# Another order of steps in a four-image attention kernel, three fp32 and two bf16 operand slots, and gathers issued by two engines

## What was changed

`ATT_RING` goes from 3 to 2 and `REL_RING` from 2 to 3. `INTERLEAVE` is another string, four steps longer than before because `fc1` is now two steps and `qk_load` of layer 0 is no step of the chains; its loads hang on a symbol of their own, `A` to `D` (stage `sides`). The step `shift` is gone. For the first two images ScalarE issues the gathers of axis 1 and SP those of axis 0. The weights of layer 0 are loaded behind the first image's gathers, and those of layer 2 behind the second image's `rel_rows`; `b_proj0` moves to the segment loaded before.

```diff
-ATT_RING, REL_RING, HID_RING = 3, 2, 2
+ATT_RING, REL_RING, HID_RING = 2, 3, 2
+SHARED_GATHERS = 2
...
-    (None, [("rel", 2 * NPOS * 6), ("bv0", C), ("pad_mask", WS + 1)]),
-    (None, [("b_proj0", C), ("w_proj0", 2 * C), ("w_fc1_0", 2 * F)]),
+    (None, [("rel", 2 * NPOS * 6), ("bv0", C), ("pad_mask", WS + 1), ("b_proj0", C)]),
+    (None, [("w_proj0", 2 * C), ("w_fc1_0", 2 * F)]),
...
-    CHAIN += [("rel", 0, 1), ("parts", 0, 1), ("v", 0, 1), ("rel_load", 0, 1), ("qk_load", 0, 1), ("shift", 0, 1),
+    CHAIN += [("rel", 0, 1), ("parts", 0, 1), ("v", 0, 1), ("rel_load", 0, 1),
...
-              ("stats", LN_OF_MLP[_l], 1), ("ln", LN_OF_MLP[_l], 1), ("fc1", _l, 1), ("fc2", _l, 1)]
+              ("stats", LN_OF_MLP[_l], 1), ("ln", LN_OF_MLP[_l], 1), ("fc1", _l, 2), ("fc2", _l, 1)]
...
 INTERLEAVE = (
-    "aaabcabcaacbdabbbdaacababcdaaaaadbacabbabbcbbaaaaaadbbbaabccaaadcbcaacdccabcbbbabcccabbacdbbbadbcccbcddc"
...
+    "ababaddacAcbcaaabdacbcabbcaaaaaaaBbaddbdaaaaaabbbbbbaabaaabcCccdaabbbbbbaDcccaccbaabbbbdadccbababdddbdcb"
...
-    return [next(chains["abcd".index(image)]) for image in INTERLEAVE]
+    return [next(chains["abcd".index(image)]) if image in "abcd" else ("sides", 0, "ABCD".index(image), 0) for image in INTERLEAVE]
...
+        def gather(eng, u, axis):
+
+            pitch = NPOS * NH
+            for tile_, p, token, row0, rows_, cols in REL_PIECES:
+                src = rel_scratch[u, token, (axis * NM + (row0 if axis == 0 else 0)) * NH:]
+                step_r = pitch * cols + (NH if axis == 0 else 0)
+                step_c = pitch + (NH if axis == 1 else 0)
+                src = bass.AP(src.tensor, src.offset, [[step_r, rows_], [step_c, cols], [1, WS * NH]])
+                eng.dma_start(rel[u][p:p + rows_ * cols, tile_, axis * WS * NH:(axis + 1) * WS * NH], src)\
+                   .then_inc(rel_loaded[u], 16)
...
-            for n in L0_SEGMENTS:
-                load(n)
...
+                    for axis in range(1 if NTH[stage, k, u] < SHARED_GATHERS else 2):
+                        gather(sp, u, axis)
...
-                if (stage, k, u) == ("qk_load", 0, 1):
+                if (stage, NTH.get((stage, k, u))) == ("rel_load", 0):
+                    for segment in L0_SEGMENTS:
+                        load(segment)
+                if (stage, NTH.get((stage, k, u))) == ("rel_rows", 1):
                     for segment in L2_SEGMENTS:
                         load(segment)
...
-                if (stage, k) == ("qk_load", 0):
+                if stage == "sides":
...
+                if stage == "rel_load" and NTH[stage, k, u] < SHARED_GATHERS:
+                    act.wait_ge(rel_written[u], 16)
+                    gather(act, u, 1)
```

More of the change, by code:

```diff
@@ L109 @@
     ("rel", [("w_proj1", 2 * C), ("bv1", C)]),
-    ("b_proj0", [("dft", NT * 2 * MODES), ("fw1", FP * P), ("idft", 3 * N)]),
+    ("w_proj0", [("dft", NT * 2 * MODES), ("fw1", FP * P), ("idft", 3 * N)]),
 ]
@@ L153 @@
 INTERLEAVE = (
-    "aaabcabcaacbdabbbdaacababcdaaaaadbacabbabbcbbaaaaaadbbbaabccaaadcbcaacdccabcbbbabcccabbacdbbbadbcccbcddc"
-    "babcddaabbccdcabddcddcabaccdcabcdabcdacbcadadbcddbbccaddbcddadcbddcdacdadcdbbcdabaadccbbabddbaadbbadcaba"
-    "cadadacabbdccacacdacadbbbabbabbccabddadbddbcdccdbdcbcbcdacddccabddcacdddddbddcdcadbdbcdabdcdcdcdcdcbdcbd"
+    "ababaddacAcbcaaabdacbcabbcaaaaaaaBbaddbdaaaaaabbbbbbaabaaabcCccdaabbbbbbaDcccaccbaabbbbdadccbababdddbdcb"
+    "bacccccbcadddbacbccccadbcccaacdbcdcddadbcadabccdddddbdbccdaddabcaddcbdbcadcadcaaacbabcdbbabdaabaaaadabbd"
+    "cbadacdcabbbbdccbccadcbadcbbbdaabccbccbcbcacbbacdabddcdadccddbbcdacbddcdddddddcaddbcdadbdcdcdbcddcdcdcdb"
+    "dcad"
 )
@@ L173 @@
 ATTENTIONS = [_u for _s, _k, _u, _n in ORDER if (_s, _k) == ("parts", 1)]
-OPERANDS = [_u for _s, _k, _u, _n in ORDER if (_s, _k) == ("qk_load", 0)]
+OPERANDS = [_u for _s, _k, _u, _n in ORDER if _s == "sides"]
 GROUPS = [(_k, _u, ATTN_STEPS[_k][_n][1]) for _s, _k, _u, _n in ORDER if _s == "attn" and ATTN_STEPS[_k][_n][::2] == ("S", 0)]
@@ L189, in psum_uses @@
         kinds = {"ln": "s", "qk": "b", "v": "b", "rel": "bb", "rel_rows": "b", "top": "b", "top_rows": "s",
-                 "mix": "s", "proj": "b", "fc1": "bb", "fc2": "b", "hid": "s", "adapt": "b", "dft": "b",
+                 "mix": "s", "proj": "b", "fc1": "b", "fc2": "b", "hid": "s", "adapt": "b", "dft": "b",
                  "mix1": "b", "mix2": "b", "idft": "b"}.get(stage, "")
@@ L204 @@
 LAST_STEP = {step[0]: step for step in ORDER}
-TOPS = [_u for _s, _k, _u, _n in ORDER if (_s, _k) == ("top_rows", 1)]
+TOPS = [_u for _s, _k, _u, _n in ORDER if (_s, _k, _n) == ("top", 1, TOP_STEPS[1] - 1)]
 LAST_L0 = [_u for _s, _k, _u, _n in ORDER if (_s, _k) == ("fc1", 0)][-1]
@@ L556, in _ @@
                 if (stage, k, u) == ("stats", LN_L1, LAST_L0):
-                    for count in all_filled([USES["fc1", 0, u2, 0][1] for u2 in range(B)]):
+                    for count in all_filled([USES["fc1", 0, u2, 1][0] for u2 in range(B)]):
                         sp.wait_ge(*count)
@@ L767, in _ @@
                     have(pe, f"w_fc1_{k}")
[L768 to L772, removed]
+                    for count in inputs(uses[0], *USES["ln", LN_OF_MLP[k], u, 0]):
+                        pe.wait_ge(*count)
+                    for m in range(4 * n, min(4 * n + 4, FM)):
                         for kt in range(2):
-                            last = mm(tile(use)[:, m % 4 * N:(m % 4 + 1) * N], w_fc1_all[k][:, kt, m * P:(m + 1) * P],
+                            last = mm(tile(uses[0])[:, m % 4 * N:(m % 4 + 1) * N], w_fc1_all[k][:, kt, m * P:(m + 1) * P],
                                       xt_all[u][:, kt, :], start=kt == 0, stop=kt == 1)
-                        if m % 4 == 3 or m == FM - 1:
-                            last.then_inc(full[use[0]], 1)
+                    last.then_inc(full[uses[0][0]], 1)
                 if stage == "fc2":
                     have(pe, f"w_fc2_{k}")
-                    for count in inputs(uses[0], *USES["fc1", k, u, 0]):
+                    for count in inputs(uses[0], *USES["fc1", k, u, 0], *USES["fc1", k, u, 1]):
                         pe.wait_ge(*count)
@@ L795, in _ @@
                 if stage == "adapt":
-                    pe.wait_ge(hid_step, (NTH[stage, k, u] + 1) * 3)
+                    pe.wait_ge(hid_step, (NTH["hid", 0, u] + 1) * 3)
                     for count in inputs(uses[0]):
@@ L837, in _ @@
                 if stage == "idft":
-                    pe.wait_ge(z_step, (NTH[stage, k, u] + 1) * 3)
+                    pe.wait_ge(z_step, (NTH["mix2", 0, u] + 1) * 3)
                     for count in inputs(uses[0]):
@@ L938, in _ @@
                     have(act, "b_fc1")
[L939 to L943, removed]
+                    act.wait_ge(*filled(uses[0]))
+                    for m in range(4 * n, min(4 * n + 4, FM)):
+                        last = nc.scalar.activation(ft[u][:, m, :], tile(uses[0])[:, m % 4 * N:(m % 4 + 1) * N], ACT.Gelu,
                                                     bias=b_fc1[:, k, m:m + 1])
-                        if m % 4 == 3 or m == FM - 1:
-                            last.then_inc(taken[use[0]], 1)
+                    last.then_inc(taken[uses[0][0]], 1)
                 if stage == "hid":
@@ L1201, in _ @@
                     gp.memset(v[u][:, :, :, HD], 1.0).then_inc(setup_v[u], 1)
-                if stage in ("parts", "fc1"):
+                if stage in ("parts", "fc1") and n == 0:
                     norm, bias = (LN_OF_ATTN, "b_proj") if stage == "parts" else (LN_OF_MLP, "b_fc2_")
```

## What the kernel has to compute

```python
# L0: attention in windows of 14 x 14 (padded to 28 x 28), 12 heads of 16, with relative positions
win = windows(pad(layer_norm(x)))
q, k, v = split(win @ w_qkv + b_qkv)
attn = einsum('bqd,bkd->bqk', q * scale, k)
attn = attn + rel_h[..., None] + rel_w[:, :, :, None, :]     # rel_h = q . Rh, rel_w = q . Rw
x = x + unwindow(softmax(attn) @ v @ w_proj + b_proj)
x = x + gelu(layer_norm(x) @ w_fc1 + b_fc1) @ w_fc2 + b_fc2
# L1: adapter
hid = layer_norm(x) @ W1 + b1
x = x + (hid * sigmoid(1.702 * hid)) @ W2 + b2
# L2: attention over all 256 tokens, then an MLP of the same shape
h = x + softmax(q @ k.T * scale) @ v @ proj_w + proj_b
x = h + gelu(layer_norm(h) @ lin1_w + lin1_b) @ lin2_w + lin2_b
# L3: 2-d real FFT, two block-diagonal complex layers (8 blocks of 24), softshrink, inverse FFT, + x
```

## The kernel as it stood

| | before |
|---|---|
| median of three runs | 370.94 us |
| profiled execution, own time | 367.06 us |
| its span | 365.2 us |
| mean granted TensorE clock | 0.902 of full speed |
| TensorE matmuls busy | 319.5 us (87%) |
| VectorE busy | 177.6 us (49%) |
| ScalarE busy | 140.4 us (38%) |
| GpSimd busy | 39.7 us (11%) |
| costliest matmuls: fc1 (L774) | 43.0 us, x192 |
| layer-0 `top` and `attn` logits (L595, L581) | 28.7 us and 27.2 us, x192 each |
| busy share of the DMA engines in 55 to 65 us | 0.93 |

### Its profile

The page is one execution under the profiler, slowest core; times in us unless marked ns, Lnnn a source line. Parts: engine busy times, 40 slices in busy tenths (PEclk is TensorE's granted clock), DMA queues, the critical chain, the costliest instruction groups (busy, mean ns, idle before and its releaser), DMA issues. The chain is left out here.

```text
span 365.2 us, 6348 instructions
## 1 busy us (share of the span) xinstructions
PE 319.5 (87%) x2460; PEld 251.9 (69%) x2460; DVE 177.6 (49%) x439; ACT 140.4 (38%) x255; POOL 39.7 (11%) x87
## 2 busy tenths in 40 slices
PE   1877695799789989899998979798889999999996
PEld 1665574776467768778877757545566877988986
DVE  3522256423434544573664797748954731530125
ACT  3353311042203165326665325165275556244030
POOL 1252000000000210200301031001020000120000
PEclk9999969555855699999999999959999999999999
DMA  8944449200111011000071037810171000000002
GB/s 248 244 153 126 145 136 324 56 2 23 50 49 34 5 42 38 3 2 3 6 206 49 3 99 217 262 47 2 28 205 31 3 1 3 2 23 0 0 2 66
DMA packets 19575, 26.85 MB, mean 74 GB/s; under 512 B 2821, under 2 KB 15889, under 8 KB 19162
## 3 DMA queue, kind: packets, MB, share of 16 engines
q1 hardware_dynamic: 17978, 23.61, 23.3%
q10 hardware_dynamic: 1568, 2.84, 2.1%
HBM read 15.14 MB, written 8.21 MB: 64 GB/s over the span
## 5 line engine op out<-in xcount | busy, mean ns | idle before, releaser
L1083 DVE TENSOR_REDUCE top<-big 98x4 f32<-98x784 f32 (+1 forms) x48 | 51.5, 1094 | 55.5 <-PE big L595 43.3
L920 ACT ACTIVATE probs<-big 98x784 f32<-98x784 f32 (+1 forms) x48 | 43.1, 923 | 55.9 <-PE big L581 44.9
L774 PE MATMUL big<-area,par 128*128 128x256 f32 x192 | 43.0, 381 | 0.6 <-DVE top L1083 0.6
L774 PEld LDWEIGHTS big<-area,par 128*128 128x128 f32 x192 | 35.9, 190 | 7.0 <-issue 2.4
L595 PE MATMUL big<-k_side,q_side 47*98 47x196 f32 x192 | 28.7, 463 | 13.4 <-DMA q_side<-rel_turned 13.4
L595 PEld LDWEIGHTS big<-k_side,q_side 47*98 47x98 f32 x192 | 23.2, 234 | 16.7 <-issue 15.6
L1151 DVE TENSOR_TENSOR x<-big,x 128x384 f32<-128x384 f32 x20 | 11.1, 555 | 44.7 <-PE big L784 33.4
L784 PE MATMUL big<-par,area 128*128 128x192 f32 x192 | 32.8, 327 | 0.1
L1194 POOL TENSOR_TENSOR var<-mv,eps 128x2 f32<-128x2 f32 x20 | 4.1, 205 | 258.8 <-DVE mv L996 258.8
L784 PEld LDWEIGHTS big<-par,area 128*128 128x128 f32 x192 | 31.2, 189 | 0.8 <-issue 0.6
L581 PE MATMUL big<-q_side,k_side 48*98 48x196 f32 x192 | 27.2, 419 | 0.6 <-DMA q_side<-area 0.6
(11 more groups left out here) (119 smaller groups left out, 445.1 us busy)
## 6 DMA issues: line engine op xcount, KB each, us to landing
rel_scratch<-area ACTq DMA_DIRECT2D x4, 660.0 KB, 5.2
qs<-q_parts SPq DMA_DIRECT2D x4, 576.0 KB, 4.8
ks<-k_main SPq DMA_DIRECT2D x4, 384.0 KB, 5.7
par<-packed SPq DMA_DIRECT2D x1, 1440.0 KB, 5.8
q_side<-rel_turned SPq DMA_DIRECT2D x16, 84.0 KB
par<-packed SPq DMA_DIRECT2D x1, 1154.0 KB, 9.4
q_parts<-qk_part SPq DMA_DIRECT2D x4, 288.0 KB, 2.8
par<-packed SPq DMA_DIRECT2D x1, 1056.0 KB, 11.3
```

Source lines behind the costliest of these rows:

```text
L774: last = mm(tile(use)[:, m % 4 * N:(m % 4 + 1) * N], w_fc1_all[k][:, kt, m * P:(m + 1) * P], xt_all[u][:, kt, :], start=kt == 0, stop=kt == 1)
L920: nc.scalar.activation(probs[nth % 2][0:rows, kt, :, 0:cols], tile(uses[0])[0:rows, :].rearrange("p (j n) -> p j n", j=GH)[:, :, 0:cols], ...
L1083: vec.tensor_reduce(into, src, AX.X, ALU.max, negate=True).then_inc(taken[uses[0][0]], 1)
```

## Measured

The kernel now needs 8.8% less time.

The kernel after the change takes 338.93 us (median of 4 runs, 336.48 to 342.02), the kernel before 370.75 us on the same chip. The ratio is 0.9117 (95% interval 0.9057 to 0.9177): 8.8% faster, about twice of what was forecast. A ratio compares the fast runs alone, those within 1.5% of the fastest of their kernel, while a median is of all its runs. The profiled execution took 338.1 us with a span of 336.2 us, against 367.06 us and 365.2 us.

The account below looks back on a forecast made before the run. TensorE was taken to bound the kernel, its first 130 us running badly through waits and half clock. The sum was 370.9 - 8 (waits) - 10 (clock) + 3 (bf16 slot) = 356 us, 8 times in 10 between 338 and 372 us.

Parts of the forecast that it names:

- waits for the relative terms: TensorE's three layer 0 `top` waits for the DMA bringing `rel_turned` into `q_side`, 13.4 us in all; 8 us were to go.
- the missing bf16 slot: With two bf16 slots, layer 1's third image loads only after the first image's logits: 3 us added.
- Half of the clock's price: Half clock in the first 130 us costs some 20 us; fewer idle stretches were to save about 10 us.
- Issuing the gathers on two engines and moving the weights: ScalarE issues five of ten gathers for two images, weights go behind the rows; part of the 8 us gain.
- Layer 2's weights behind the second image's rows: Large weight loads, issued ahead of the second image's rows before, go behind them; no size of its own.
- A third fp32 slot: Lets the third image's operands be loaded before the first image's logits are done; no size of its own.
- ScalarE standing still for the scratch write and the issues: ScalarE waits for the scratch write to land and issues for 3.8 us, twice, mostly where it has slack.
- The 6.2 us for a layer norm: TensorE's wait for one layer norm, 6.2 us, named among the waits behind which the clock stands at half.
- The strongest way to the slower side: Layer 1's third and fourth images each wait 6 us for their slot, half clock behind both: 383 us; slower 0.17.

## Looking back

### Why the prediction was right in its direction and wrong in its size

The forecast was 356 us, some 15 us less than before; measured were 338.9 us against 370.75 us, 31.8 us less. The main cause of the outcome is the order of the steps, in particular how much other work TensorE has between an image's transposed relative terms and its first use of them. With the new order alone the kernel took 351.3 us (ratio 0.957), and with all of the DMA changes on the old order and the old slots it took 373.1 us (ratio 1.013). Of the 8.8% the order brings 4.3% by itself; the rest needs the order and one of two remedies for the first image's gathers, without which TensorE waits some 7 us for them: the gathers shared by SP and ScalarE, or layer 0's weights loaded later. With the new order and slots and neither remedy the kernel took 355.8 us (ratio 0.961).

- *The step that failed: 8 of the 13.4 us of waits for the relative terms would go, and 3 us would come back for the missing bf16 slot.* That is 5 us less idle time, and 16.8 us was measured. Both terms were mis-sized. All of the 13.4 us went, since 8.5 us of matmuls stand between the first image's transposition and its first logits where 2.9 us stood. The waits for the first gathers that came in their place are 1.8 us. The bf16 slot (one of three that hold the operands of the second attention) cost nothing: SP did hold the third image's load for 6.5 us, until the first image's last logits, as the prediction had it, but TensorE had other work and waited for no such load. With the slots put back the kernel took 336.9 us (326.4 to 343.5), beside 338.9 us. The idle time that TensorE spends ahead of the transpositions of the layer norms, with no releaser in the profile, also fell from 8.3 to 3.2 us, which the sum did not have.
- *Half of the clock's price, 10 us, would go.* Near in size: TensorE's busy time fell by 12.2 us for the same matmuls, and the mean granted clock rose from 0.902 to 0.939. The 192 matmuls of `top` in layer 0 went from 463 to 381 ns each. The price itself was more than the 20 us worked out: with both groups of weights early the same 2460 matmuls took 293.4 us, 26 us less than before the change. And the clock did not follow the idle time as the prediction has it: with the new order alone idle time fell by 11.1 us (45.7 to 34.6) and busy time only by 5.2 us (319.5 to 314.3). That the term came out near is in part luck.
- *Issuing the gathers on two engines and moving the weights would speed the rows up.* Half right. The sharing saves issue time, 8.6 us on SP alone against 4.0 us on SP beside 4.8 us on ScalarE. Its worth hangs on the weights: with both groups of weights early, the sharing takes the kernel from 355.8 us (ratio 0.961) to 327.7 us (0.888), and with them late from 340.0 to 338.9 us, nothing that can be told. With the weights early the first gathers start 9.7 us after the write to scratch that they wait for is issued, with the weights late 4.9 us, both with all gathers on SP. The Trainium skill says in "DMA: Bandwidth & Descriptors", section "Issuing engines are not separate DMA queues", that issuing on several engines saves only the sequencer's time; the traces agree, as 8.6 us became two issues side by side of 4.0 and 4.8 us.
- *Layer 2's weights behind the second image's rows would help.* No help, and probably a loss. With the old order and the weights late, the second image still waited 5.7 us (6.0 before). With the new order and these weights alone put back early, the kernel took 330.7 us (326.6 to 342.6), ratio 0.883 against 0.912, some 3% less; but with the old slots and the weights late one run also took 326.4 us, so the loss is likely and not settled. Late, they keep the DMA engines 0.95 busy as a DMA of 2.8 KB (the pad row) is on its way that the first image's outputs wait for; TensorE waits 1.4 us, and then stands at half clock from 67 to 101 us.
- *A third fp32 slot would spare the third image a wait.* Not seen. With two fp32 slots SP does wait 14.9 us, in two waits, for last logits before it loads the third and the fourth image's operands, but TensorE waits for none of these loads.
- *ScalarE standing still for the scratch write and the issues* was put at nothing, for its slack. That held: TensorE waits 3.9 us in all for ScalarE, before and after.
- *The 6.2 us for a layer norm* were named beside the waits that lower the clock. They are the start of the kernel before its first matmul, and they grew to 7.5 us. They were not in the sum.
- *The strongest way to the slower side*, TensorE waiting 6 us each for the third and fourth images' bf16 slot with half clock behind each, did not come: TensorE waited for neither load, and the clock was whole there but for one slice.

What remains open is why the clock falls where it does. In the kernel after, a wait of 1.4 us is followed by 34 us at half clock. With both groups of weights early, waits of 2.7 and 1.8 us are followed by none so long. With layer 2's weights alone early the clock fell to half for 13.5 us after TensorE had been busy for 16.0 of 16.1 us. The kind of work may matter as much as the waits: the long stretches at half clock all lie where TensorE does mostly fp32 logits and outputs of layer 0, while behind waits of 7.1, 7.0 and 4.0 us for the gathers, ahead of the matmuls of `rel` and `v`, full clock was back in under 10 us. That was not tried by itself. The runs of one and the same kernel (new order, old slots) took from 326.4 us at a mean clock of 0.989 to 343.5 us at 0.930. The weights and the wait for the pad row stand side by side in the timeline; that this wait makes the clock fall is not shown. The issue-only idle ahead of the layer norms' transpositions was not followed up either.

### What to carry to other kernels

When a long chain of DMAs feeds TensorE, place other TensorE work of at least the chain's length between producer and consumer: the order of the steps took away the 13.4 us of such waits, and the changes of the DMAs gave nothing without it (ratio 1.013), while they were worth about as much as the order on top of it. Where two measures cure the same wait, undoing one alone may show nothing, so undo both before either is called useless. Move a large load only after looking at which small DMAs will then share the engines with it: here a kernel with weights put where they seemed out of the way was some 3% slower than one with them early (330.7 us), though the spread of the runs leaves that unsettled. And when SP waits for a slot, look whether TensorE ever waits for the load behind it: here it did not.

### What the runs showed of the hardware that was not expected

TensorE stayed at 1.2 GHz, half its clock, with hardly a pause in its work. The window of 66 to 101 us in the kernel after:

```profile
66.00:101.00 35.00, 34.34 (x265) 24.21 (x267) 14.98 (x41) 8.25 (x13) 0.00 (x0) 0.51 0.25 60
```

It is busy for 34.34 of 35 us at a granted clock of 0.51, and no wait of over 1 us stands in it but the 1.4 us at its start. The Trainium skill says in "TensorE: Matmul & The Clock Gate", section "What's actually happening", that the default state is throttled and activity releases the throttle. Busy time in this trace did not release it for 34 us, so the rows decide: a busy TensorE in the profile is no sign that the clock comes back. Nor does it keep the clock: with layer 2's weights alone early it was busy for 16.0 of 16.1 us up to 78.6 us at full clock and at half clock from 79 to 92.5 us, still without a pause. The time of one kernel (new order, old slots) varied by 5% with its mean clock.
